# A graph network's building loop: the branch to the general path behind it, adjacency laid out by steps, and a first fifth of the edge codes ahead

## The chip, the cores and the metric

One NeuronCore of a Trainium2 chip runs the whole program. TensorE multiplies, VectorE, ScalarE and GpSimd compute elementwise, SyncE (SP) issues transfers; each engine has its own instruction stream, and they meet through semaphores. The metric is the device time of one execution in microseconds, the median over repeated runs.

## The reference

A graph with 3125 nodes of 64 features and 53125 directed edges, sorted by destination, with one 64-feature vector per edge. `src` and `dst` are inputs, so nothing about the graph is known when the program is built.

```python
# layer 0
h = x @ W.T
s = segment_sum(h[src], dst); cnt = segment_sum(1, dst)
x = layernorm(x + where(cnt > 0, s / max(cnt, 1), 0))
# layer 1, two rounds t, h starts as x
msg_in = concat([h[dst], h[src], e], axis=1)
a = msg_in @ W_msg[t] + b_msg[t]
act = where(deg > 0, segment_sum(a, dst) / max(deg, 1), act)
h = gru_cell(act, h, W_ih[t], W_hh[t], b_ih[t], b_hh[t])
# end
out = layernorm(x + h)
```

The GRU cell has gates r and z (sigmoid) and a candidate (tanh) over 3 x 64 columns of `act @ W_ih + b_ih` and `h @ W_hh + b_hh`.

## The kernel before, in words

The segment sums over `h[src]` are matrix products with the adjacency matrix A: 3125 sources by 3125 destinations, counts in fp16, held in SBUF as 125 partitions by 25 source blocks (`s`) by 3125 destinations (`d`), tile `big`, view `A3`. It is built once and then used by the layer-0 sweep and by both rounds.

**Ahead of the loop.** `dst` and `src` are loaded as 125 rows of 425. VectorE forms a key per edge (block of the source, destination group, source in block; L494 to L504) and GpSimd gathers, from a scratch in DRAM, five windows of keys, one row of 128 per group of 5 destinations (625 groups), and one window of destinations for each 25 destinations (L382, L389). Where a window begins is found by six matmuls (L994) and counted by VectorE (L507 to L515, WINDOWS order). TensorE transposes the windows (L1028, L1033), VectorE cuts the keys into a low and a high code (L539 to L544), and ScalarE writes each code twice side by side in bf16 (`lo2`, `hi2`, L840, L842). TensorE also combines the weights of the two rounds (L999 to L1024) and GpSimd splits the summed biases into three bf16 parts (L394 to L406, with the semaphore `bias_done`).

VectorE checks on the way that the windows hold every edge, that `dst` is sorted without gaps and that x is not too large (`stats`, L522 to L535, L546 to L554). The sum of the checks becomes `flag`; every engine waits for it, loads it into a register and branches: the usual path if it is zero, otherwise a slow general path (not taken with these inputs).

**The building loop** (`build_step`, 12 steps of 250 destinations and one of 125). VectorE makes one-hots of the codes in 6 batches per step (`one_hots`, L565, a pair of instructions per batch, low and high) and of the edge windows (`one_es`, L574). TensorE multiplies low by high one-hots of each group of 5 destinations into PSUM (`adjacency`, L1050), ScalarE moves 4 groups at a time into A3 (`unit`, L847). Between batches TensorE sums edge features (`edge_features`, L1061, from a ring of ten windows that SP, L288, and GpSimd, L419, load), runs the layer-0 sweep over the step before (`gcn_sweep`, L1068, 13 and 12 matmuls), and counts degrees (`degrees`, L1083). `one_hots` of batches 0 and 1 of a step wait only for batches 3 and 4 of the step before, so VectorE runs two batches ahead. x is split into a high part and a rest in fp16: ScalarE writes the high part (L969), GpSimd subtracts it (L450), ScalarE writes the rest (L873), GpSimd adds the high part back (L454).

**After the loop** the layer-0 result is transposed back (`gcn_back`, L1128), normalized, and two rounds of seven tiles follow (`rounds`): a sweep of 25 matmuls over A3 with 500 destinations (`sweep`, L1119), the gates (`dense`) and the GRU arithmetic.

The order on each engine is written out by hand; an engine's instructions run in program order, and a wait stops everything behind it on that engine.

Of the kernel before, what the change touches and what calls it, by code (L numbers as in the profile page):

```python
# [25 lines left out]
N, H, E = 3125, 64, 53125  # L26
P = 125
# [22 lines left out]
MID = 1562.0  # L50
WINDOWS = (5, 0, 1, 2, 3, 4)
UBANK = (0, 1, 2, 3, 6)
# [25 lines left out]
def build(nc, x, src, dst, e, w0, w_msg, b_msg, w_ih, w_hh, b_ih, b_hh, out):  # L78
# [3 lines left out]
    with ctx:  # L82
# [26 lines left out]
        A3 = big[:, :].bitcast(f16)[:, 0:NB * N].rearrange("p (s d) -> p s d", s=NB)  # L109

        def carve(base):

            at = [0]
# [38 lines left out]
        take = carve(big)  # L152
# [15 lines left out]
        found_f = take(6 * EC).rearrange("p (j c) -> p j c", j=6)  # L168
# [8 lines left out]
        stats, bad, bad1 = take(5), take(5), take(1)  # L177
# [5 lines left out]
        bi_in, bh_in = [take(3 * H) for _ in range(2)], [take(3 * H) for _ in range(2)]  # L183
# [6 lines left out]

        iota_n = take(N)
# [8 lines left out]
        maskm1 = take(N)  # L200

# [10 lines left out]
        W_LOADS = 16 * (2 + 2 * 6)  # L212
# [16 lines left out]
        rows_set = sem("rows_set")  # L229
        codes_ready, codes_twice = sem("codes_ready"), sem("codes_twice")  # L230
# [38 lines left out]
        def _(sp):  # L269
# [22 lines left out]
            def usual():  # L292
                with sp.Fori(1, ITS) as it:
                    load_windows(it, 0, SS_SP, True)
                load_windows(ITS, 0, LS, True)

            def general():

                for s in range(SS_SP):
                    sp.wait_ge(e_in[s], 16)  # L300
# [12 lines left out]
            load_windows(0, 0, SS_SP, False)  # L313
            sp.wait_ge(flag_ready, 1)
            bad_inputs = sp.value_load(flag[0:1, 0:1], min_val=0, max_val=5)
            with sp.If(bad_inputs == 0):
                usual()
            with sp.Else():
                general()
# [9 lines left out]
        def _(pool):  # L329
# [43 lines left out]
            for j, total in enumerate((E, E, N, E - N, N * H)):  # L373
                pool.memset(bad[0:1, j:j + 1], float(total)).then_inc(consts, 1)
# [5 lines left out]

            pool.wait_ge(ptrs_ready, 1)
            pool.indirect_dma_start(out=ewin_i[0:P, :], out_offset=None, in_=dst.rearrange("(n o) -> n o", o=1),  # L382
                                    in_offset=bass.IndirectOffsetOnAxis(ap=ptr_i[0:P, 5:6], axis=0)
                                    ).then_inc(ewin_in, 16)
            pool.wait_ge(key_out, 16)
            key_rows = key_dram.rearrange("(n o) -> n o", o=1)
            for j in range(5):
                pool.wait_ge(ptrs_ready, j + 2)
                pool.indirect_dma_start(out=kwin[0:P, j, :], out_offset=None, in_=key_rows,  # L389
                                        in_offset=bass.IndirectOffsetOnAxis(ap=ptr_i[0:P, j:j + 1], axis=0)  # L390
                                        ).then_inc(kwin_in, 16)
            bc = Chain(pool, bias_c)
            tt = nc.gpsimd.tensor_tensor
            bc.done(tt(part_of[0:BR, :], ident[0:BR, 0:3], ident[0:BR, 32:BR], ALU.add))  # L394
            pool.wait_ge(bias_ready, 2)
            bf = bias_f[0:BR, :]
            for k in range(3):
                bc.done(pool.tensor_copy(bpart[k][0:BR, :], bf))
                if k < 2:
                    bc.done(tt(bf, bf, bpart[k][0:BR, :], ALU.subtract))  # L400
            for k in range(3):
                to = bf if k else bsel[0:BR, :]
                bc.done(tt(to, bpart[k][0:BR, :], part_of[0:BR, k:k + 1].to_broadcast([BR, 4 * H]), ALU.mult))
                if k:
                    bc.done(tt(bsel[0:BR, :], bsel[0:BR, :], bf, ALU.add))
# [64 lines left out]
            with pool.Else():  # L470
                general()
# [835 lines left out]
```

## Time and profile before

| | before |
|---|---|
| median of 3 runs | 364.89 us (364.66 to 365.39) |
| profiled execution | 365.72 us |
| its span in the trace | 364.0 us |
| TensorE matmul busy | 305.9 us (84%) |
| VectorE busy | 214.9 us (59%) |
| ScalarE busy | 152.8 us (42%) |
| GpSimd busy | 55.8 us (15%) |

The span is what the trace covers; the rest of the execution lies around it. PE is TensorE's matmul side, PEld its weight loads (which overlap), DVE VectorE, ACT ScalarE, POOL GpSimd, SPq a transfer issue. Busy shares are averages over stages: ahead of 44 us the engines take turns, from 44 to 205 us the building loop runs, and behind it the rounds.

### The profile page before, as it was taken

The page shows a single profiled execution, that of the slowest core. Times are in us where ns is not written, and L with a number is a line of the kernel's source. Part 1 is how long each engine was busy: PE and PEld are TensorE (multiplying, and loading weights), DVE is VectorE, ACT ScalarE, POOL GpSimd, SP SyncE. Part 2 cuts the span into 40 slices and gives each one's busy share as a digit, 9 for nine tenths or more (in the row PEclk, how much of TensorE's full clock was granted, in tenths as well). Part 3 has the DMA queues.
Part 4 walks back from the last instruction along what each step waited for, and adds up shares of the span by engine and source line. Part 5 has one row for each costly group of instructions (what it writes and reads, how often), then busy time and mean ns, then how long its engine had stood idle before and what let it go on. Part 6 is the DMA issues. An engine that isn't in the chain of part 4 may idle for free.

```text
span 364.0 us, 7739 instructions
## 1 busy us (share of the span) xinstructions
PE 305.9 (84%) x2809; PEld 236.0 (65%) x2809; DVE 214.9 (59%) x534; ACT 152.8 (42%) x344; POOL 55.8 (15%) x102
## 2 busy tenths in 40 slices
PE   0476059999999999999999859879999999999840
PEld 0243039988998898989898845446666646666630
DVE  3953793856886678766874198341333353444583
ACT  0213461665666556755776465331222221111421
POOL 6164355011011101111010121111111000000001
PEclk9999999999999999999999757998999999999985
DMA  4342003143334433442432000000000000000022
GB/s 105 84 137 71 0 32 116 31 146 82 123 100 134 123 86 115 117 146 75 129 90 74 2 0 2 2 0 0 2 0 2 0 1 2 0 0 2 0 46 49
DMA packets 24465, 20.24 MB, mean 56 GB/s; under 512 B 9420, under 2 KB 23520, under 8 KB 24428
## 3 DMA queue, kind: packets, MB, share of 16 engines
q1 hardware_dynamic: 18202, 14.68, 14.4%
q0 software_dynamic: 1776, 3.73, 3.4%
q10 hardware_dynamic: 4450, 1.33, 1.6%
q8 instruction: 24, 0.39, 0.4%
q14 instruction: 13, 0.11, 0.1%
HBM read 18.71 MB, written 1.01 MB: 54 GB/s over the span
## 4 chain that ended last, share of the span: by engine, by line
PE 74%; DVE 17%; ACT 3%; issue 2%; DMA 1%; POOL 0%; PEldq 0%; DVEq 0%; ACTq 0%; POOLq 0%
PE PS L1061 18%; PE PS L1119 15%; PE PS L1050 12%; PE PS L1068 9%; PE PS L1165 5%; PE PS L1169 4%; DVE rdeg L565 2%; PE PS L1138 2%; PE PS L1083 2%; DVE work L621 2%; PE PS L1180 2%; PE PS L1154 1%; DMA big<-in_dst 1%; PE PS L1075 1%; DVE work L613 1%
## 5 line engine op out<-in xcount | busy, mean ns | idle before, releaser
L565 DVE TENSOR_TENSOR rdeg<-work 128x1008 bf16<-128x1008 bf16 (+1 forms) x127 | 83.3, 705 | 43.0 <-PE PS L1050 41.7
L847 ACT ACTIVATE big<-PS 128x500 f16<-128x500 f32 (+2 forms) x163 | 84.8, 589 | 55.1 <-PE PS L1050 54.7
L1119 PE MATMUL PS<-big,work 125*128 125x500 f16 (+1 forms) x350 | 70.9, 357 | 0.0
L1061 PE MATMUL PS<-work 128*64 128x25 f32 x1000 | 66.7, 223 | 0.0
L1061 PEld LDWEIGHTS PS<-work 128*64 128x64 f32 x1000 | 64.1, 145 | 2.7 <-issue 0.4
L1119 PEld LDWEIGHTS PS<-big,work 125*128 125x128 f16 x350 | 32.5, 98 | 32.7 <-issue 1.9
L1050 PE MATMUL PS<-rdeg 128*128 128x125 bf16 x401 | 35.0, 230 | 7.8 <-DVE rdeg L565 7.5
L1068 PE MATMUL PS<-big,work 125*128 125x250 f16 (+1 forms) x325 | 39.8, 276 | 0.0
L681 DVE TENSOR_TENSOR work<-work,PS 125x256 f32<-125x256 f32 (+1 forms) x14 | 5.5, 392 | 55.7 <-ACT work L958 55.6
L1050 PEld LDWEIGHTS PS<-rdeg 128*128 128x128 bf16 x401 | 26.1, 103 | 15.7 <-DVE rdeg L565 8.1
L1068 PEld LDWEIGHTS PS<-big,work 125*128 125x128 f16 x325 | 31.2, 102 | 3.1
L419 POOL DMA_DIRECT2D work<-in_edge_attr x24 | 13.1, 544 | 113.6 <-PE PS L1061 112.3
L1165 PE MATMUL PS<-w_he,HE 128*125 128x256 f32 x100 | 30.4, 386 | 0.0
L958 ACT ACTIVATE work<-PS 125x512 f32<-125x512 f32 (+1 forms) x14 | 7.7, 551 | 52.8 <-PE PS L1169 51.3
L1169 PE MATMUL PS<-w_ag,work 128*125 128x192 f32 x100 | 24.8, 330 | 0.0
L1169 PEld LDWEIGHTS PS<-w_ag,work 128*125 128x125 f32 x100 | 19.1, 191 | 3.0
L1165 PEld LDWEIGHTS PS<-w_he,HE 128*125 128x125 f32 x100 | 18.3, 193 | 1.5 <-issue 0.2
L565 DVE TENSOR_TENSOR work<-work 128x1008 bf16<-128x1008 bf16 (+1 forms) x25 | 18.5, 739 | 0.0
L1050 PE MATMUL PS<-work,rdeg 128*128 128x125 bf16 x224 | 17.8, 226 | 0.2 <-DVE work L565 0.2
L468 POOL TENSOR_TENSOR HE<-HE,rdeg 64x500 f32<-64x500 f32 (+1 forms) x7 | 7.9, 1125 | 56.8 <-ACT rdeg L897 56.8
L574 DVE TENSOR_TENSOR work<-work 128x500 f32<-128x500 f32 x25 | 15.8, 672 | 0.0
L1050 PEld LDWEIGHTS PS<-work,rdeg 128*128 128x128 bf16 x224 | 14.4, 101 | 1.1 <-DVE work L565 0.4
(183 smaller groups left out, 306.5 us busy)
## 6 DMA issues: line engine op xcount, KB each, us to landing
work<-in_edge_attr SPq DMA_DIRECT2D x101, 128.0 KB, 2.3
work<-in_edge_attr POOLq DMA_DIRECT2D x24, 128.0 KB, 2.8
X<-in_x ACTq DMA_DIRECT2D x1, 781.2 KB
out<-work SPq DMA_DIRECT2D x1, 500.0 KB
out<-work SPq DMA_DIRECT2D x1, 250.0 KB
big<-in_dst SPq DMA_DIRECT2D x1, 207.5 KB
big<-in_src SPq DMA_DIRECT2D x1, 207.5 KB
key_scratch<-big SPq DMA_DIRECT2D x1, 207.5 KB
```

The source lines that it names most:

```text
L419: pool.dma_start(ering[:, s, :, :], e[bass.ds(at, SWIN), :].rearrange("(p c) f -> p c f", c=SC)).then_inc(e_in[s], 16)
L468: nc.gpsimd.tensor_tensor(HE[H:128, cols], HE[H:128, cols], rdeg[H:128, cols], ALU.mult).then_inc(emean_ready, 1)
L565: v.tensor_tensor(two[:, 0:m, 0:KW].rearrange("p g (k t) -> p g k t", t=2), codes[:, bass.ds(it * SG + first, m), :].unsqueeze(2).to_broad ...
L574: v.tensor_tensor(one_e[:, k:k + 5, :, :], ecode[:, bass.ds(it * SS + k, 5), :].unsqueeze(3).to_broadcast([128, 5, SC, SD]), iota_d.unsque ...
L847: act.activation(A3[:, :, bass.ds(it * STEP + 20 * u, n * GD)].rearrange("p s (g d) -> p s g d", g=n), bank(UBANK[u % 5], n * P).rearrange ...
L958: a.activation(rz[0:P, 0:n, :], gates[:, 0:n, 0:2 * H], ACT.Sigmoid).then_inc(rz_ready, 1)
L1050: ins = mm(bank(UBANK[u % 5])[:, k * P:k * P + P], one_lo[i % 3][:, g - first, :], one_hi[i % 3][:, g - first, 0:P], start=True, stop=True)
L1061: ins = mm(PS[H:128, 5, s * SD:(s + 1) * SD], ering[:, s, c, :], one_e[:, s, c, :], start=(c == 0), stop=(c == SC - 1))
L1068: ins = mm(bank(7, w), xparts[0:P, s, :], A3[0:P, s, bass.ds(i * STEP, w)], start=(s == 0), stop=(s == NB - 1))
L1119: ins = mm(bank(S % 2, w), parts[S // NT][0:P, s, :], A3[0:P, s, TILE * t:TILE * t + w], start=(s == 0), stop=(s == NB - 1))
L1165: mm(PS[0:P, at, lo:lo + 4 * H], own, w_he[r][:, :], start=False, stop=False)
L1169: ins = mm(PS[0:P, at, lo:lo + 3 * H], mean, w_ag[r][:, :], start=False, stop=i % 2 == 1 or i == n - 1)
```

## The change

- The branch on `flag` moves behind the building loop on every engine. The loop, SP's and GpSimd's edge window loads and the split of x run without it; `general()` reloads what the loop has overwritten. The load-time tiles that shared memory with A3 start at word 20000 of it (`LATE`).
- A3 is laid out by steps: within a step of 250 destinations, source block after source block (`a3`, `a3_tile`, `a3_unit`). A round's sweep of 500 destinations reads two runs of 250; the layer-0 sweep reads one run of 250.
- The key chain of VectorE comes ahead of the four instructions that lead to the found matmuls. The start positions of the edge windows are taken after the second found window, in the pointer loop, with a wait for their matmul.
- Only the first key window (125 of 625 groups) is transposed and cut into codes ahead of the loop. The other four are transposed at the end of step 0; VectorE cuts them ahead of step 1, batches 0, 1 and 3, and waits for ScalarE's copies ahead of step 2, batch 0. The checks are spread over steps 3 to 6, and TensorE sums them at the end of step 5.
- ScalarE writes x's high part between the weights of the two rounds. x's square and its sum come in step 2.
- The recurrent weights and the biases are added by GpSimd (eight more instructions in the bias chain) instead of by extra matmuls; the bias rows are loaded three times each (12 loads instead of 4). GpSimd's first window loads and its subtraction of x stand ahead of the bias chain.

```diff
-        A3 = big[:, :].bitcast(f16)[:, 0:NB * N].rearrange("p (s d) -> p s d", s=NB)
+        A3 = big[:, :].bitcast(f16)
+        def a3(it, s, lo, hi):
+            w = min(STEP, N - it * STEP)
+            at = it * NB * STEP + s * w
+            return A3[:, at + lo:at + hi]
+        def a3_tile(t, s):
+            if t == NT - 1:
+                return a3(ITS, s, 0, P)
+            steps = A3[:, 0:ITS * NB * STEP].rearrange("p (i s d) -> p i s d", i=ITS, s=NB)
+            return steps[:, 2 * t:2 * t + 2, s, :]
...
# GpSimd
+            pool.wait_ge(estart_ready, 1)
+            load_windows(0, SS_SP, SS, False)
+            pool.wait_ge(xhigh_ready, 1)
+            nc.gpsimd.tensor_tensor(X0[0:P, :, :], X0[0:P, :, :], xparts[0:P, :, 0:H], ALU.subtract
+                                    ).then_inc(xrest_ready, 1)
+            pool.wait_ge(ewin_in, 16)
+            pool.wait_ge(kwin0_in, 16)
+            pool.wait_ge(kwin_in, 4 * 16)
...
+            pool.wait_ge(w_done, 3)
+            for r in range(2):
+                rows = slice(32 * r, 32 * r + 3)
+                own = w_he[r][0:H, 0:2 * H]
+                bc.done(tt(own, own, wh_in[r][0:H, 0:2 * H], ALU.add))
+                bc.done(tt(bias_f[rows, 0:3 * H], bias_f[rows, 0:3 * H], bi_in[rows, :], ALU.add))
+                bc.done(tt(bias_f[rows, 0:2 * H], bias_f[rows, 0:2 * H], bh_in[rows, 0:2 * H], ALU.add))
+                bc.done(pool.tensor_copy(bias_f[rows, 3 * H:4 * H], bh_in[rows, 2 * H:3 * H]))
...
# VectorE, in the pointer loop
+                if n == 1:
+                    dve.wait_ge(est_t, 1)
+                    v.tensor_copy(estart_i[0:1, :], bank(EST)[0:1, 300:300 + NS]).then_inc(estart_ready, 1)
...
+            def low_codes(groups, from_):
+                ch.done(v.tensor_copy(key_i[:, groups], from_))
+                ch.done(v.tensor_scalar(lo_i[:, groups], key_i[:, groups], 127, None, ALU.bitwise_and))
+                dve.sem_inc(codes_ready, 1)
+            def high_codes(groups):
+                ch.done(v.tensor_scalar(hi_i[:, groups], key_i[:, groups], 7, None, ALU.logical_shift_right))
+                ch.done(v.tensor_tensor(hi_c[:, groups], hi_i[:, groups], gbase[:, groups], ALU.subtract))
+                dve.sem_inc(codes_ready, 1)
             dve.wait_ge(win_t, 1)
+            low_codes(slice(0, P), bank(1, P))
+            high_codes(slice(0, P))
             dve.wait_ge(codes_twice, 2)
+            def checks(it, i):
+                if (it, i) == (1, 0):
+                    dve.wait_ge(win_t, 2)
+                    low_codes(slice(P, 4 * P), bank(7, 3 * P))
+                if (it, i) == (1, 1):
+                    low_codes(slice(4 * P, NG), bank(4)[:, 300:300 + P])
+                if (it, i) == (1, 3):
+                    high_codes(slice(P, NG))
+                if (it, i) == (2, 0):
+                    dve.wait_ge(codes_twice, 5)
+                if (it, i) == (3, 0):
+                    ch.done(v.tensor_scalar(ok_g, hi_c, 0.0, None, ALU.is_ge))
...
+                if (it, i) == (6, 0):
+                    dve.wait_ge(stats_sum, 1)
...
             def build_step(it, ng, ns):
                 for i in range(6):
+                    checks(it, i)
                     one_hots(it, i, ng)
...
# ScalarE
+            def more_codes(it, u):
+                for k, (at, dst2, codes, lo, hi) in enumerate((((1, 4), lo2, lo_i, P, 4 * P), ((1, 6), lo2, lo_i, 4 * P, NG),
+                                                               ((1, 10), hi2, hi_c, P, NG))):
+                    if (it, u) == at:
+                        act.wait_ge(codes_ready, 3 + k)
+                        act.activation(dst2[:, lo:hi, :], codes[:, lo:hi].unsqueeze(2).to_broadcast([128, hi - lo, 2]),
+                                       ACT.Copy).then_inc(codes_twice, 1)
+                if (it, u) == (2, 6):
+                    act.wait_ge(x_whole, 1)
+                    act.activation(xsq[0:P, :, :], X0[0:P, :, :], ACT.Square, accum_out=xsum[0:P, :]).then_inc(xsq_ready, 1)
...
# TensorE, end of build_step
+                if it == 0:
+                    pe.wait_ge(kwin_in, 4 * 16)
+                    key_windows(1, 4, bank(7))
+                    key_windows(4, 5, bank(4)[:, 300:300 + P]).then_inc(win_t, 1)
+                if it == 5:
+                    pe.wait_ge(stats_ready, 1)
+                    mm(bank(4, 512, 1)[:, 300:305], ones[:, 0:1], stats, start=True, stop=True).then_inc(stats_sum, 1)
...
# TensorE, main; the other engines in the same way
+            build_step(0, SG, SS, False)
+            pe.wait_ge(parts_ready, 1)
+            for it in range(1, ITS):
+                build_step(it, SG, SS, True)
+            build_step(ITS, LG, LS, True)
+            pe.wait_ge(unit_free, 5 + SU * ITS + LU)
+            pe.wait_ge(esum_free, ITS + 2)
+            pe.wait_ge(bias_done, 1)
             pe.wait_ge(flag_ready, 1)
             bad_inputs = pe.value_load(flag[0:1, 0:1], min_val=0, max_val=5)
             with pe.If(bad_inputs == 0):
-                usual()
+                rounds(False)
```

## Rows read from the trace of the kernel before

**Rows 1.** The chain that ended last, its shares of the span by engine.
```profile
PE 74%; DVE 17%; ACT 3%; issue 2%; DMA 1%; POOL 0%; PEldq 0%; DVEq 0%; ACTq 0%; POOLq 0%
```
**Rows 2.** Busy time by stretch (length, busy by engine, PEclk, DMA share, GB/s).
```profile
43.88:52.77 8.89, 3.06 (x24) 2.29 (x25) 8.89 (x11) 5.12 (x8) 4.63 (x3) 1.00 0.10 30
52.77:64.70 11.93, 11.93 (x109) 11.45 (x109) 5.14 (x8) 3.45 (x7) 6.85 (x3) 1.00 0.32 93
...
77.20:89.00 11.80, 11.77 (x167) 10.64 (x166) 8.74 (x14) 7.62 (x17) 1.07 (x2) 1.00 0.37 113
```
**Rows 3.** Timeline, 6 to 24 us (start, duration, engine, line, operation, [idle before, releaser]).
```profile
6.70 0.39 DVE L488 TENSOR_SCALAR big<-big 125x425 f16<-125x425 f32 x1
...
7.83 1.00 DVE L491 SCALAR_TENSOR_TENSOR big<-big 125x750 f16<-125x750 f32 x1
...
8.57 0.28 ACTq L821 DMA_DIRECT2D X<-in_x  x1
...
12.73 0.60 DVE L504 SCALAR_TENSOR_TENSOR big<-big 125x425 f32<-125x425 f32 x1
...
20.27 1.23 POOL L389 DMA_INDIRECT big<-key_scratch,big  x1 [4.01 <-DVE big L515]
...
23.04 0.43 DVE L521 CAST big<-big 125x512 f32<-125x512 int32 x1 [2.62 <-DMA big<-in_dst,big]
```
**Rows 4.** Timeline, 25 to 43 us.
```profile
25.62 1.11 PE L1028 MATMUL PS<-ident,big 125*128 125x125 f32 x4
...
28.74 0.95 PE L1017 MATMUL PS<-big 128*128 128x192 f32 x2
...
31.90 1.30 PE L1033 MATMUL PS<-ident,big 125*128 125x125 f32 x5
...
33.00 0.67 POOL L400 TENSOR_TENSOR big<-big 35x256 f32<-35x256 f32 x1
...
36.80 0.68 DVE L539 CAST big<-PS 128x500 int32<-128x500 f32 x1
...
37.51 0.29 DVE L540 CAST big<-PS 128x125 int32<-128x125 f32 x1
37.83 0.60 DVE L541 TENSOR_SCALAR big<-big 128x625 int32<-128x625 int32 x1
...
39.36 1.25 ACT L840 ACTIVATE work<-big 128x1250 bf16<-128x1250 int32 x1 [4.54 <-DVEq L543]
...
42.50 0.14 DVE L554 CAST flag<-big 1x1 int32<-1x1 f32 x1
```
**Rows 5.** Timeline, 43 to 60 us; the second row is one of the first row's five.
```profile
43.88 5.88 DVE L565 TENSOR_TENSOR rdeg<-work 128x1008 bf16<-128x1008 bf16 x5 [1.24 <-PEq L1230]
...
45.66 3.50 DVE L565 TENSOR_TENSOR rdeg<-work 128x1008 bf16<-128x1008 bf16 x1
...
45.17 3.46 POOL L450 TENSOR_TENSOR X<-X,work 125x1600 f32<-125x1600 f32 x1 [5.65 <-ACT work L969]
...
53.63 5.78 POOL L454 TENSOR_TENSOR X<-X,work 125x1600 f32<-125x1600 f32 x1 [3.84 <-ACT work L873]
```
**Rows 6.** Timeline, steps 1 to 3 of the building loop.
```profile
66.95 2.42 PE L1068 MATMUL PS<-big,work 125*128 125x250 f16 x13
...
79.61 1.55 PE L1068 MATMUL PS<-big,work 125*128 125x250 f16 x13
...
86.66 1.28 DVE L565 TENSOR_TENSOR rdeg<-work 128x1008 bf16<-128x1008 bf16 x2 [1.22 <-PE PS L1050]
...
87.24 0.60 ACT L847 ACTIVATE big<-PS 128x500 f16<-128x500 f32 x1
...
90.19 1.39 PE L1050 MATMUL PS<-rdeg 128*128 128x125 bf16 x16
```
**Rows 7.** Timeline, the first work behind the loop.
```profile
204.85 4.89 PE L1128 MATMUL PS<-ident,HE 64*125 64x64 f32 x24 [0.41 <-issue]
```

More of the change, by code:

```diff
@@ L182, in build @@
         bm_in = [take(1) for _ in range(2)]
-        bi_in, bh_in = [take(3 * H) for _ in range(2)], [take(3 * H) for _ in range(2)]
+        bi_in, bh_in = take(3 * H), take(3 * H)
         wmt = [take(4 * H) for _ in range(2)]
@@ L189, in build @@
         bsel = take(4 * H)
+        take = carve(big)
         iota_n = take(N)
@@ L1003, in _, with weights @@
                 ins.then_inc(wt_ready, 1)
+            pe.wait_ge(ptrs_ready, 1)
+            mm(bank(EST)[0:1, 300:300 + NS], ptr_f[0:P, 5:6], ident[0:P, 0:P], start=True, stop=True).then_inc(est_t, 1)
             pe.wait_ge(wt_copied, 2)
             nc.tensor.transpose(bank(6, H), w0_in[0:H, :], ident[0:H, 0:H]).then_inc(w0t_ready, 1)
-            pe.wait_ge(ptrs_ready, 6)
-            pe.wait_ge(estart_ready, 1)
-            for r in range(2):
+            pe.wait_ge(w_done, 1)
+            def weights(r):
+                rows = slice(32 * r, 32 * r + 3)
@@ L1023, in _ @@
-                mm(bank(5)[rows, 3 * H:4 * H], ones[0:1, 0:3], bh_in[r][0:1, 2 * H:3 * H], start=True, stop=True
-                   ).then_inc(wp_ready, 1)
-                if r == 0:
-                    pe.wait_ge(ewin_ready, 1)
-                    for c in range(SC):
-                        ins = nc.tensor.transpose(bank(2)[:, c * NS:(c + 1) * NS],
-                                                  ewin_f[0:P, :].rearrange("p (e c) -> p e c", c=SC)[:, :, c], ident[0:P, 0:P])
-                    ins.then_inc(ewin_t, 1)
@@ L1031, in _ @@
-            pe.wait_ge(kwin_in, 5 * 16)
-            for j in range(5):
-                ins = nc.tensor.transpose(bank(j // 4)[:, (j % 4) * P:(j % 4) * P + P], kwin[0:P, j, :], ident[0:P, 0:P])
-            ins.then_inc(win_t, 1)
-            pe.wait_ge(stats_ready, 1)
-            mm(bank(3, 5, 1), ones[:, 0:1], stats, start=True, stop=True).then_inc(stats_sum, 1)
+                    pe.wait_ge(w_done, 2)
+                mm(bank(6, 3 * H), wmt[r][:, 0:2 * H], wi_in[r], start=True, stop=True)
@@ new lines, in weights, with key_windows @@
+                mm(bank(7)[:, 0:3 * H], wmt[r][:, 2 * H:4 * H], wi_in[r], start=True, stop=True)
+                mm(bank(7)[rows, 3 * H:6 * H], bm3[r], wi_in[r], start=True, stop=True).then_inc(wp_ready, 1)
+            def key_windows(first, end, at):
+                for j in range(first, end):
+                    ins = nc.tensor.transpose(at[:, (j - first) * P:(j - first) * P + P], kwin[0:P, j, :], ident[0:P, 0:P])
+                return ins
+            weights(0)
+            pe.wait_ge(ewin_ready, 1)
@@ new lines, in _ @@
+            pe.wait_ge(ptrs_ready, 3)
+            for c in range(SC):
+                ins = nc.tensor.transpose(bank(0)[:, c * NS:(c + 1) * NS],
+                                          ewin_f[0:P, :].rearrange("p (e c) -> p e c", c=SC)[:, :, c], ident[0:P, 0:P])
+            ins.then_inc(ewin_t, 1)
+            weights(1)
+            pe.wait_ge(ptrs_ready, 4)
+            pe.wait_ge(kwin0_in, 16)
+            key_windows(0, 1, bank(1)).then_inc(win_t, 1)
+            pe.wait_ge(w_done, 3)
```

302 lines of the change are left out of this document (152 added, 150 removed).

## The prediction

> **What bounds the kernel now.** I read the chain that ended last first: 74% TensorE, 17% VectorE [rows 1]. TensorE is the bound of the body, so a second of work saved on another engine is worth nothing there. Then the busy times by stretch [rows 2]. In the building loop a settled step, 77.20 to 89.00, takes 11.80 us and TensorE is busy for 11.77 of it; VectorE has 3 us to spare, ScalarE 4. The first step is different: from 43.88 to 52.77 VectorE is busy all the time and TensorE for 3.06 us of 8.89, then TensorE is busy without a gap for 11.93 us. The change leaves matmul work of the loop and of the rounds alone. What it can win is the time ahead of 43.88, which is a serial chain through VectorE, DMA, TensorE and ScalarE; so the timeline of that stretch is the third view [rows 3, 4], and the start of the loop the fourth [rows 5].
>
> **The start of the loop, moved ahead.** Before, the chain is: key ready 13.33, found windows, gather of the edge codes' destinations landed at 23.04 (VectorE waits 2.62 us for that DMA), both halves of the weights, all five key windows transposed (31.90), statistics, codes, flag at 42.64, branch, first one-hot at 43.88 [rows 3, 4]. In the new order:
> - The key chain comes ahead of four instructions that ran from 6.70 to 8.83 [rows 3], so key is ready 2.1 us sooner, at 11.3. The found matmuls start later for it, at 11.3 + 2.1 = 13.4, still about when VectorE reads them. The start positions of the edge windows come after two pointers instead of six, less a new wait of VectorE for their matmul, which stands behind the weight transposes: SP's window loads begin some 2 us sooner.
> - The gather of destinations does not get the 2 us. x is issued at 8.57 by a queue where an issue costs 0.28 us [rows 3]; eight more bias loads stand ahead of it, 8 x 0.28 = 2.2 us and a little for the first ones, so about 11.0. The key write was issued right behind 13.33 and its first reader (L389) could go only at 20.27; both it and the gather seem to be held by x. I move what is behind x by 2.4 us: destinations at 25.4, and 0.6 more because the edge windows start sooner and share the engines: 26.0. The first key gather, 20.27 + 2.4 = 22.7, lands before it is wanted.
> - From there: cast 0.43, four transposes 1.11, three weight matmuls for r=1 (one of 192 columns, two records, took 0.95 with its tail; I take 0.75 each), one key transpose 0.3: 30.0. Casts, mask, shift and subtraction of 125 columns at 0.25 to 0.3 each, ScalarE's two copies at 0.4 each (1.25 for 1250 elements, of which 250 remain) behind its copies of the r=1 weights: 31.9 [rows 3, 4]. The statistics, the flag and the branch are gone from here.
>
> So the loop starts at 31.9 instead of 43.88: **minus 12.0**. Both ends: 29.3 if the gathers are not held behind x, 35.5 if x and the windows hold them for three more.
>
> The Trainium skill says (DMA: Bandwidth & Descriptors, Issuing engines are not separate DMA queues) that transfers started by several engines run on the same 16 DMA engines and interleave. Interleaving freely, the key write would land some 2 us after its issue and the gather near 20, and the start would be about 29.3; the wait of L521 and the late L389 agree with sharing but not with a fair share, so I keep 31.9.
>
> **The first step.** GpSimd's subtraction of x (3.46 us) is now ahead of the flag, but it stands behind five gathers (1.23 each and a gap, 1.5) from 22.7 and two window issues, so it comes near 31.5 and meets the one-hots again. Before it did too: one one-hot of 0.62 took 3.50 us beside it [rows 5]. That cost stays, near 2.6. New beside the one-hots is the bias chain: 7 us before, its first subtraction 0.67 [rows 4], and eight small instructions more, some 10.5 us, in which VectorE has about eight builds to make. A VectorE scalar operation of 625 took 0.60 beside that chain; I take 0.2 us per build: **plus 1.5**. Ends: 0, as x's addition (L454) shows, where GpSimd was the one that stretched, 5.78 instead of 3.46 [rows 5], and plus 4, if each build waits for a whole GpSimd instruction. SP's and GpSimd's later window loads wait for used slots, not for the flag, and stay as they were.
>
> The Trainium skill (GPSIMD Engine Reference, Specifications) has GpSimd share its SBUF interfaces with VectorE, with contention where a VectorE instruction has two SBUF inputs, as a one-hot has. The 3.50 us row agrees, the 5.78 row says the loser may be GpSimd; by the rule alone the term would be at its upper end.
>
> **Work moved into the loop.** Four key windows are transposed at the end of step 0 on TensorE, which is the bound there: 5 took 1.30, so **plus 1.05**. In its old place TensorE waited for statistics right after, so nothing was paid.
>
> The next is the largest new cost. At step 1, batch 0, VectorE waits for the last of those transposes before it builds. Until now it had two batches of step 1 built during step 0's edge matmuls, and TensorE went from step to step without a gap. Queued behind the wait are the codes (cast of 375 from PSUM 0.55, between 0.29 and 0.68; mask 0.4 from L541), batch 0 (a pair is 1.28), codes of the last 125 (0.55), batch 1 (1.28) [rows 4, 6]. TensorE gets batch 0 at 2.35 us, batch 1 at 4.2 and is through with it at 5.2 us, where without a wait both take 1.84: **plus 3.4**. Bounds: 2.3, if only the first wait is exposed, and 4.5.
>
> TensorE runs slow all through step 0: thirteen sweep matmuls took 2.42 us at 66.95 and 1.55 at 79.61 [rows 6], the lower and the higher of its two rates (1.2 and 2.4 GHz), though the granted clock column has 1.00 in both stretches. It rose in the first sweep, behind unbroken work. The sweep now comes after a gap, and I take two more us of slow work, worth half: **plus 0.8** (0 to 2.5).
>
> At step 2, batch 0, VectorE waits for ScalarE's third code copy, placed ahead of unit 10 of step 1. ScalarE's unit 9 ends at 87.84, the copy of 1000 elements takes 1.0, and TensorE wants batch 0 at 90.19, one step on [rows 6]: the first pair is ready at 90.2, the second at 91.5 where it is wanted at 90.6: **plus 0.85** (0 to 1.5). The rest of the checks: at most 1.4 us of VectorE ahead of a batch, where it is idle 1.22 us before batch 1 alone [rows 6]; ahead of batch 3 the cover is 1.1 us, so **plus 0.3** once (0 to 1.5). ScalarE's square of x (1.5) has the 4 us per step that ScalarE is idle [rows 2]: nothing. The old cover is gone if VectorE slips by over a microsecond per half step.
>
> **The branch.** Register load and branch took 42.64 to 43.88, 1.24 us [rows 4, 5]. It is off the front (counted above) and now stands between the last evacuation and the back transposes at 204.85 [rows 7], on all engines at once: **plus 1.15** (0.7 to 2).
>
> **The layout.** Adjacency by steps makes the moving operand of the rounds two runs of 250 instead of 500, and one sweep operand 250 straight. Same elements, same instructions: 0. No row shows an operand broken in two in the rounds; the nearest is the sweep operand of 250 at 1.55 us for thirteen [rows 6]. Ends minus 1 and plus 3.
>
> **Sum.** -12.0 + 1.5 + 1.05 + 3.4 + 0.8 + 0.85 + 0.3 + 1.15 = -2.95. The profiled execution took 365.72 (span 364.0, 1.7 around it), so 362.8 profiled; the median of the three runs is 364.89, 0.83 less than it, so **361.9**.
>
> **Rivals.**
> - A, the start gives more: key and gathers get through beside x, start at 29.3, GpSimd's subtraction is then over before the builds, so neither collision costs (minus 2.6, minus 1.5), and TensorE pays 1 less at step 1. -2.95 - 2.6 - 2.6 - 1.5 - 1.0 = -10.6 at the most; I take 357.5 for half of these coming true. For: all of these loads are independent. Against: L389 sat until 20.27.
> - B, slower: TensorE's rate doesn't rise in step 1, because the sweep comes in pieces between waits on VectorE. Eighty edge matmuls, three batches and the degrees took 11.93 at the low rate; three more batches (3) and the 25 sweep matmuls (2.42 / 13 each, 4.7) make 19.6 for a step of 11.8: plus 8, 370. It is slower than before from 3 us of lost gain on, six us of slow work. For: it took until the sweep at 66.95 even without gaps. Against: once the codes are there the sweep's thirteen and twelve follow within 6 us of unbroken work.
> - C, the gathers land late: the start at 35 or later eats the gain; 364.9, about no change.
> - D, the layout slows sweeps: plus 3, 364.9 too.
>
> **Chances.** Forecast 0.6, A 0.18, B 0.08, C and D 0.14. Forecast alone 359.5 to 364.2. The range reaches to A and to C: 358.0 to 365.3. A difference under 0.2% (0.7 us) cannot be told from none: faster (below 364.2) 0.77, within 0.10, slower (above 365.6) 0.13.
>
> **What would show it.** The first one-hot near 31.9, and which of destinations, weights or codes VectorE waits for just ahead. One-hots of over 0.7 us beside GpSimd. Four transposes at the end of step 0, then TensorE idle for VectorE twice, together 3.4 us. Thirteen sweep matmuls of step 1 between 1.55 and 2.7 us. At step 2 a VectorE wait for ScalarE. Steps of 11.80 from then on; a gap of over a microsecond after the loop. I am wrong if the start is outside 29 to 35.5, if TensorE stays slow into step 2, or if the rounds' length changes by over 2 us.

## The result: 368.05 us, slower than before

The changed kernel took 368.05 us (median of 20 runs, 364.38 to 369.92) against 364.67 for the kernel before (20 runs, 363.85 to 365.59): ratio 1.0093, 95% interval 1.0074 to 1.0111. I had said 361.9 and a range up to 365.3. So the sign is wrong and the time is outside the range. The profiled execution is the slowest of the twenty, 369.92 us with a span of 368.2; it is set here against the profiled execution of before (365.72, span 364.0), so its account explains 4.2 us where the medians differ by 3.4. Ratios leave out executions over 1.5% above the fastest of their kernel, here this one.

The chain that ended last answers [rows 1]; below it is the page's row of TensorE's granted clock in 40 slices:

```profile
PE 69%; DVE 15%; DMA 6%; ACT 3%; ACTq 3%; issue 2%; POOL 0%; DVEq 0%
```
```profile
PEclk9997555799999989999999856998999999999985
```

A DMA has 6% of the chain, where it had 1%. The page's row by line says which: x. The clock row can't be set against the 1.00 of [rows 2]: matmuls ran at the low rate in step 0 of the kernel before too (109 of them in 11.93 us there, 107 in 11.59 here), whatever its column says.

The timeline of the changed kernel, 11 to 37 us, against [rows 3, 4] (start, duration, engine, line, operation, [idle before, what ended it]):

```profile
11.02 0.28 ACTq L904 DMA_DIRECT2D X<-in_x  x1
...
17.87 1.22 POOL L434 DMA_INDIRECT big<-key_scratch,big  x1 [0.57 <-DMA key_scratch<-big]
...
20.10 5.98 SPq L315 DMA_DIRECT2D work<-in_edge_attr  x8
...
25.08 0.43 DVE L571 CAST big<-big 125x512 f32<-125x512 int32 x1 [2.72 <-DMA big<-in_dst,big]
...
30.00 0.29 DVE L586 TENSOR_TENSOR big<-big 128x125 f32<-128x125 int32 x1
...
33.44 1.54 ACT L923 ACTIVATE work<-X 125x1600 f16<-125x1600 f32 x1 [11.86 <-DMA X<-in_x]
...
35.06 3.02 POOL L440 TENSOR_TENSOR X<-X,work 125x1600 f32<-125x1600 f32 x1 [8.71 <-ACT work L923]
...
36.32 0.40 ACT L928 ACTIVATE work<-big 128x250 bf16<-128x250 f32 x1
36.76 1.86 DVE L638 TENSOR_TENSOR rdeg<-work 128x1008 bf16<-128x1008 bf16 x1 [6.46 <-ACT work L928]
```

Everything that I had followed was in time: destinations at 25.08 (I had 26.0), codes cut at 30.3 (30.0). But ScalarE sat 11.86 us on x, at its copy of x's high half, and behind that copy stand the weight copies of r=1 and both code copies. VectorE idled 6.46 us for the last code copy. The loop began at 36.76, not 31.9.

The body of the loop, by stretch (length, busy by engine, granted clock, DMA share, GB/s), against [rows 2]. The stretches are the one-hots' head start, the rest of step 0, step 1, and step 2:

```profile
36.76:46.53 9.77, 4.01 (x32) 3.05 (x32) 9.77 (x12) 4.93 (x8) 9.02 (x12) 0.50 0.00 2
46.53:58.12 11.59, 11.59 (x107) 11.30 (x107) 2.98 (x3) 3.03 (x7) 9.50 (x11) 0.50 0.32 93
58.12:77.40 19.28, 15.94 (x171) 13.48 (x170) 12.55 (x23) 9.05 (x20) 1.96 (x4) 0.70 0.16 45
77.40:89.60 12.20, 11.88 (x166) 10.66 (x166) 11.35 (x20) 8.96 (x20) 1.11 (x3) 1.00 0.41 124
```

Step 1 is long for two reasons in one row: TensorE is idle for 3.3 us of it and, at a mean clock of 0.70, slow in most of the rest. A second place is not in this view but in the waits of the loop (waiting line, what ended it, total us, times, longest):

```profile
DVE rdeg L638 <- ACT work L928: 6.5, 1, 6.5
DVE big L626 <- PE PS L1211: 6.1, 1, 6.1
DVE rdeg L638 <- ACT work L937: 5.1, 1, 5.1
```

The first is the start, the third the wait of step 2 that I had counted. The second, in step 6, I had not. In the timeline there:

```profile
125.13 0.19 PE L1211 MATMUL PS<-big,ones 128*1 128x5 f32 x2
...
127.11 0.63 PE L1145 MATMUL PS<-rdeg 128*128 128x125 bf16 x8 [1.78 <-DVE rdeg L638]
...
128.30 1.02 PE L1145 MATMUL PS<-rdeg 128*128 128x125 bf16 x8 [0.56 <-DVE rdeg L638]
...
129.11 2.49 PE L1163 MATMUL PS<-big,work 125*128 125x250 f16 x13
```

TensorE sends the sum of the statistics (the summed checks) as the last thing of step 5, and VectorE waits for it ahead of the first one-hot of step 6, so its lead of two batches is gone. TensorE then idles 1.78 and 0.56 us, and the granted clock is at its lower level (1.2 GHz) from 127.5 to 130.9: the thirteen sweep matmuls, 1.55 us at full clock [rows 6], took 2.49. Step 6 took 15.42 us instead of 11.80.

Each step is taken from the degree count that ends the one before to its own. After less before, the account closes (us):

| part | predicted | measured |
|---|---|---|
| first one-hot (43.88 before) | -12.0 | -7.12 |
| step 0 from the first one-hot on | +1.5 | -0.07 |
| step 1 with the four transposes | +5.25 | +6.27 |
| step 2 | +0.85 | +0.36 |
| step 3 | +0.3 | +0.22 |
| step 6 | none | +3.6 |
| branch | +1.15 | +1.17 |
| rounds and end | 0 | -0.14 |
| sum | -2.95 | +4.3 |

The profiled executions differ by 4.20; the rest is rounding and the ends of the span. The parts that hang on the clock, in steps 1 and 6, are those of this one execution.

### The profile page after: what moved, and what is told of

Read it like the earlier page. It is cut to its first block, busy times and chain, and to the rows that moved or that the text cites. A ratio compares the mean times of both kernels' runs of the same rounds, so it can differ in the third digit from the quotient of the medians.

```text
span 368.2 us, 7715 instructions
## 1 busy us (share of the span) xinstructions
PE 303.4 (82%) x2781; PEld 234.6 (64%) x2781; DVE 214.4 (58%) x538; ACT 152.0 (41%) x348; POOL 60.3 (16%) x110
## 4 chain that ended last, share of the span: by engine, by line
PE 69%; DVE 15%; DMA 6%; ACT 3%; ACTq 3%; issue 2%; POOL 0%; DVEq 0%
PE PS L1156 17%; PE PS L1223 15%; PE PS L1145 11%; PE PS L1163 9%; DMA X<-in_x 6%; PE PS L1269 5%; DVE rdeg L638 4%; PE PS L1273 4%; PE PS L1242 2%; PE PS L1284 2%; DVE work L695 1%; PE PS L1258 1%; PE PS L1178 1%; PE PS L1170 1%; DVE work L687 1%
## 5 line engine op out<-in xcount | busy, mean ns | idle before, releaser
L946 ACT ACTIVATE big<-PS 128x500 f16<-128x500 f32 (+2 forms) x163 | 83.6, 574 | 63.5 <-PE PS L1145 63.2
L638 DVE TENSOR_TENSOR rdeg<-work 128x1008 bf16<-128x1008 bf16 (+1 forms) x127 | 82.8, 704 | 34.6 <-PE PS L1145 22.4
L1223 PEld LDWEIGHTS PS<-big,work 125*128 125x128 f16 x350 | 32.3, 98 | 32.9 <-issue 1.9
L1163 PE MATMUL PS<-big,work 125*128 125x250 f16 (+1 forms) x325 | 42.3, 286 | 0.0
L1163 PEld LDWEIGHTS PS<-big,work 125*128 125x128 f16 x325 | 32.6, 107 | 4.2
L647 DVE TENSOR_TENSOR work<-work 128x500 f32<-128x500 f32 x25 | 16.3, 692 | 0.0
```

What stands on the lines that cost most here:

```text
L638: v.tensor_tensor(two[:, 0:m, 0:KW].rearrange("p g (k t) -> p g k t", t=2), codes[:, bass.ds(it * SG + first, m), :].unsqueeze(2).to_broad ...
L647: v.tensor_tensor(one_e[:, k:k + 5, :, :], ecode[:, bass.ds(it * SS + k, 5), :].unsqueeze(3).to_broadcast([128, 5, SC, SD]), iota_d.unsque ...
L946: act.activation(a3_unit(it, u, n), bank(UBANK[u % 5], n * P).rearrange("p (g s d) -> p s g d", g=n, d=GD), ACT.Copy).then_inc(unit_free, 1)
L1163: ins = mm(bank(7, w), xparts[0:P, s, :], a3(i, s, 0, w)[0:P], start=(s == 0), stop=(s == NB - 1))
L1223: ins = mm(bank(S % 2, w), parts[S // NT][0:P, s, :], a3_tile(t, s)[0:P], start=(s == 0), stop=(s == NB - 1))
```

## The experiments

The theory: two things that I missed, x's landing ahead of ScalarE's code copies (4.9 us) and the wait in step 6 (3.6 us), turned the sign. The rival: the price is the codes moved into step 1, so that the change loses whatever the start does.

**ScalarE's copy of x moved behind the code copies.**

```
-                if r == 0:
-                    act.wait_ge(x_in, 16)
-                    act.activation(xparts..., X0..., ACT.Copy).then_inc(xhigh_ready, 1)
...
             # both code copies
+            act.wait_ge(x_in, 16)
+            act.activation(xparts..., X0..., ACT.Copy).then_inc(xhigh_ready, 1)
```

> The changed kernel with one move: ScalarE's copy of x's high part, which waits for x, stands behind the weight copies of round 1 and the two code copies instead of ahead of them. Theory (x's late landing, 33.4 us, holds ScalarE and through it the codes): the first one-hot starts at 31 to 32 instead of 36.76, the first evacuations wait for x's copy a little, and the time falls by 3 to 5 us, to 363 to 365. Rival (VectorE or TensorE is late by itself, x only seems to hold them): the first one-hot stays above 35 and the time within 1 us of the changed kernel's 368. A second rival: the start moves, but x's rest then stops ScalarE at unit 6 of step 0 and gives most of it back: start near 31.5, time above 366.5.

Measured 364.15 us (361.79 to 368.18, 10 runs), ratio to before 0.9989 [0.9963, 1.0015]. The first one-hot came at 31.1, 5.7 us earlier: both as the theory had them. Not all of the start's gain stayed, as the timeline of step 1 shows:

```profile
54.37 4.46 DVE L638 TENSOR_TENSOR rdeg<-work 128x1008 bf16<-128x1008 bf16 x3
...
58.30 1.02 PE L1144 MATMUL PS<-rdeg 128*128 128x125 bf16 x8 [3.44 <-DVE rdeg L638]
```

GpSimd's addition of x ran from 54.09 to 57.10 and lay on the builds (one-hots) that VectorE owed TensorE: three took 4.46 us instead of about 1.9, and TensorE's second gap grew from 0.84 to 3.44.

**VectorE's wait for the sums, two batches later.**

```
-                if (it, i) == (6, 0):
+                if (it, i) == (6, 2):
                     dve.wait_ge(stats_sum, 1)
```

> The changed kernel with VectorE's wait for the summed checks moved from ahead of batch 0 of step 6 to ahead of batch 2. Theory (the wait at batch 0 takes VectorE's lead of two batches, so TensorE idles 1.78 and 0.56 us and then its clock falls for 3.4 us): step 6 goes back to 11.8 us from 15.4, TensorE idles for VectorE nowhere there, no granted clock below 1.00 between 70 and 205 us, time 3 to 3.7 us lower. Rival (the fall of the clock near 127 us is not tied to that gap): the step gains 2.3 us only and the low rate comes back in some executions.

Measured 365.44 us (362.13 to 365.82, 10 runs), ratio 0.9998 [0.9973, 1.0024]. Its timeline at the end of step 5:

```profile
124.49 0.19 PE L1211 MATMUL PS<-big,ones 128*1 128x5 f32 x2
...
124.62 1.31 PE L1145 MATMUL PS<-rdeg 128*128 128x125 bf16 x16
124.72 0.15 DVE L626 TENSOR_TENSOR big<-PS,big 1x5 f32<-1x5 f32 x1 [2.39 <-PE PS L1211]
...
125.76 1.57 PE L1163 MATMUL PS<-big,work 125*128 125x250 f16 x13
```

TensorE goes from the sums to the next sixteen adjacency matmuls with no gap (the two batches were built), and the sweep has the full rate. Step 6 is 11.79 us. The other traces agree: step 6 takes 15.1 to 16.5 us in the four kernels that keep the wait at batch 0 and 11.8 in the six that have it at batch 2. By the medians the move is worth 2.6 us, where I had expected 3 to 3.7; by the ratios to before, each on its own chip, 3.5.

**The codes of step 1 asked for later.**

```
-                if (it, i) == (1, 0):      # four key windows
-                if (it, i) == (1, 1):      # the last 125
+                if (it, i) == (1, 2):      # both
...
-                if (it, i) == (2, 0):      # wait for the code copies
+                if (it, i) == (2, 3):
```

> The changed kernel with the later edge codes cut later: VectorE's wait for the four key windows and both low-code cuts ahead of batch 2 of step 1 instead of batches 0 and 1, and its wait for ScalarE's copies ahead of batch 3 of step 2 instead of batch 0. Theory (waits placed ahead of batches 0 and 1 take VectorE's lead): TensorE goes from step 0 to step 1 and from 1 to 2 without the 2.5, 0.84 and 0.32 us of idle time; the rate rises earlier by about those 3 us, worth 1 to 1.5 us more: time 4 to 5 us lower, 363.5. Rival (the rate rises where the sweep of step 1 ends its thirteenth matmul whatever stands ahead): 3.5 lower. Rival 2 (the layer-0 sweep, which waits for the key windows' bank, waits instead): under 2 us lower.

Four executions took 369.69, 371.07, 364.0 and 371.32 us. One is near the 363.5 that I had expected and three are above the changed kernel's median, so the total decides nothing, but the gain did not come reliably. The trace is of the first. In it the gap moved instead of going away:

```profile
66.13 0.63 PE L1145 MATMUL PS<-rdeg 128*128 128x125 bf16 x8 [1.67 <-DVE rdeg L638]
```

and by windows, step 1 and step 2:

```profile
57.44:76.64 19.20, 17.53 (x171) 15.89 (x170) 11.27 (x20) 9.56 (x21) 2.77 (x5) 0.68 0.26 69
76.64:90.47 13.83, 13.83 (x168) 12.41 (x166) 10.14 (x17) 8.70 (x20) 0.56 (x2) 0.81 0.24 65
```

The clock had risen at 61.5; behind the gap of 1.67 us it fell at 68.3 and stayed low for 13.7 us, into step 2. There TensorE is busy without a break (13.83 of 13.83) and still needs 2.0 us more than a step at full rate. In this execution the gap cost its length and the rate after it; a kernel below has a longer gap without that.

**The three together.** The edit is the sum of the three above.

> The three moves together (x's high part late, the summed checks two batches later, the later codes two batches later). If the three losses are separate places of one timeline they add: 4 + 3.5 + 4.5 = 12 us below the changed kernel, near 356, and 8 below the kernel before. If the front gain is given back in step 0 (ScalarE held by x), 359 to 360.

Measured 363.47 us (361.64 to 364.49, 10 runs), ratio 0.9962 [0.994, 0.9983]: 7 us above the 356 that adding them up had given, and outside the 359 to 360 of the other case. In step 1:

```profile
56.25 3.33 POOL L497 TENSOR_TENSOR X<-X,work 125x1600 f32<-125x1600 f32 x1
...
56.63 3.23 DVE L585 TENSOR_SCALAR big<-big 128x500 int32<-128x500 int32 x1
...
62.06 1.02 PE L1144 MATMUL PS<-rdeg 128*128 128x125 bf16 x8 [5.19 <-DVE rdeg L638]
```

The shift of the codes, 0.41 us elsewhere, took 3.23 beside GpSimd's addition, and TensorE waited 5.19 us. Step 1 came to 25.4 us instead of 19.6, which ate the 5.7 us of the earlier start.

**SP's window loads held until x has landed.**

```
+            sp.wait_ge(x_in, 16)
             # SP's first eight window loads
```

> The changed kernel, with SP's first eight edge window loads waiting for x to have landed. Theory (x's many small packets are starved by those windows, 128 KB each, and by the key gathers; in the changed kernel x moved 346 to 355 packets per us until the windows came and 24 to 120 after): x lands near 24 to 25 instead of 33.4, ScalarE no longer waits for it for 11.9 us, first one-hot at 30.5 to 32, the windows land by 36, ahead of their use; time 4 to 6 us under the changed kernel's 368. Rival (x's own 3125 small packets take that long behind the key write, or the gathers starve it): x lands after 30 and the time moves by less than 1.5.

Measured 364.35 us (363.3 to 365.4, 10 runs), ratio 0.9998 [0.998, 1.0017]. Its timeline:

```profile
27.85 1.54 ACT L924 ACTIVATE work<-X 125x1600 f16<-125x1600 f32 x1 [6.28 <-DMA X<-in_x]
...
31.17 4.98 DVE L639 TENSOR_TENSOR rdeg<-work 128x1008 bf16<-128x1008 bf16 x5 [1.64 <-ACT work L929]
```

x lands at 27.8 instead of 33.4, with no change of the instructions but one wait, and the loop starts at 31.2. So the window loads' share is shown: 5.6 us. The packets (256 bytes each) that x's queue q10 moved in one us show what else held it; q1 is SP's queue. In the changed kernel, in the one us from 15, from 19 and from 22 on (packets, MB, share of the 16 DMA engines):

```profile
q1 hardware_dynamic: 28, 0.05, 25.6%
q10 hardware_dynamic: 29, 0.01, 3.3%
...
q10 hardware_dynamic: 355, 0.09, 39.9%
...
q1 hardware_dynamic: 141, 0.13, 52.2%
q10 hardware_dynamic: 24, 0.01, 3.2%
```

It had 29 to 97 packets per us from 14 to 17 us, while the key write ran, 331 to 355 from 17 to 21, and 24 to 210 from 21 to 33, with SP's windows, GpSimd's windows and the key gathers beside it. My expectation above, 346 to 355 until the windows came and 24 to 120 after, overlooks the first dip and has the upper end too low. Here, with the windows held, two dips are left: 26 to 91 from 14 to 17 us and 29 to 160 from 21 to 24. At 354 per us each would be 2 to 3 us shorter, which is an estimate and more than makes up the 3 us by which x still lands later than I had expected. Neither the key write nor the gathers were moved in any run, so their part is read from the trace and not shown by a change. The total fell by 3.7 us, a little short of the 4 to 6 expected.

**The layout alone.** The kernel before with the adjacency laid out by steps (the new access helpers) and nothing else.

> The kernel before with nothing but the adjacency laid out by steps. Theory (the layout is free): ratio 1.000 within its interval, the rounds' sweep matmuls at 217 ns as before, a settled step within 0.02 of 11.80. Rival (an operand of two runs of 250, or the other write stride of ScalarE, costs or gives): plus or minus 1 us or more, seen in the sweeps' spacing or in the evacuations' 589 ns.

Measured 364.24 us (362.94 to 364.89, 10 runs), ratio 0.9987 [0.9969, 1.0005]. Steps of 11.79 us as before. Rival D falls.

**Both missed terms put back.** First with the wait of the window loads:

```
+            sp.wait_ge(x_in, 16)
...
-                if (it, i) == (6, 0):
+                if (it, i) == (6, 2):
```

> The changed kernel with both of the terms that the prediction missed put back: SP's first window loads wait for x, and VectorE's wait for the statistics' sums stands ahead of step 6, batch 2 instead of batch 0. Theory (the two misses, x late and the wait in step 6, explain the result between them): first one-hot near 31.2, step 1 still about 19, step 6 of 11.8 us, no low rate around 125; the two single runs brought 3.7 and 2.6 us against the changed kernel's median of 368.05, so 361.5 to 362.5, the sum that was predicted (361.9). Rival (the two gains are one and the same, a matter of where the rate falls, and don't add): 364 to 365, no faster than either alone. Second rival (what x no longer costs, the one-hots lose beside GpSimd as x comes nearer to them): first one-hot at 31.2 but the degrees of step 0 later than 51.7, 363 to 364.

Measured 360.26 us (358.74 to 361.45, 6 runs), ratio 0.9874 [0.9851, 0.9896]. Then with ScalarE's x copy late instead:

> The changed kernel with ScalarE's x-high copy behind the weight and code copies, and VectorE's wait for the statistics' sums ahead of step 6, batch 2. Window loads as in the changed kernel, so x lands at 33.4 again and only ScalarE's queue is mended. Theory: first one-hot 31.1, step 1 about 21.7 (GpSimd's addition of x falls into VectorE's builds), step 6 of 11.8; the single runs brought 3.9 and 2.6 us: 361 to 362.5. If GpSimd's addition in step 1 costs what the two rows of the single run say (2.2 us), this kernel is 0 to 2 us above the one that holds the windows behind x. Rival (not additive): 364 to 365.

Measured 360.12 us (359.35 to 360.87, 5 runs), ratio 0.9862 [0.9843, 0.9882]. With either remedy for the late x, and the wait of step 6 moved, the change wins 4.9 to 5.1 us against 365.17 on the same chip: the rival that the codes in step 1 turn the sign falls, though they are the largest price that the change pays by design (4.9 us here, with the four transposes). The two kernels end alike by different ways. In the second, GpSimd's subtraction begins after the first builds and is itself the one that is stretched (7.30 us), the bias chain comes behind it, VectorE runs undisturbed, and step 0 takes 17.8 us from the first one-hot to its degrees instead of 20.6; the addition of x then falls on step 1, which takes 22.1 instead of 18.1. So GpSimd's work costs 2.8 us in step 0 (the end of the subtraction and the bias chain together) and 4.0 in step 1, with what the clock adds, where it lies on builds that TensorE waits for. No run separates the pass over x from the chain. The first kernel's step 1 still holds the gaps that I had forecast:

```profile
56.18 1.00 PE L1146 MATMUL PS<-rdeg 128*128 128x125 bf16 x8 [2.50 <-issue]
...
58.01 1.02 PE L1146 MATMUL PS<-rdeg 128*128 128x125 bf16 x8 [0.84 <-DVE rdeg L639]
```

**The gaps closed.** The late x copy and the late wait for the sums, and in step 1 VectorE only casts the four key windows out of PSUM ahead of batch 2; masks and high codes come later, and GpSimd adds x back in step 0, ahead of its bias chain.

```
+                if (it, i) == (1, 2):
+                    ...  .then_inc(keys_read, 1)    # casts of all key windows
+                if (it, i) == (1, 4):      # masks of the low codes
+                if (it, i) == (2, 0):      # high codes
-                if (it, i) == (2, 0):
+                if (it, i) == (2, 3):      # wait for the code copies
-                        pe.wait_ge(codes_ready, 3)
+                        pe.wait_ge(keys_read, 1)
...
 # GpSimd: x added back in step 0; bias chain behind the window loads of step 1
 # ScalarE's later code copies: (1, 6), (1, 10), (2, 1) for (1, 4), (1, 6), (1, 10)
 # checks (3, 3) -> (3, 5), (4, 3) -> (4, 5)
```

> A version built from the losses seen: x's high part behind the code copies; VectorE only reads the four key windows out of PSUM ahead of step 1 batch 2, masks ahead of batch 4, high codes ahead of step 2 batch 0, and waits for the copies ahead of step 2 batch 3; checks at batches 0 and 5; summed checks read at step 6 batch 2; GpSimd adds x back in step 0 and makes the bias chain after the window loads of step 1. Theory (the lost time is TensorE's gaps and the clock that falls after them): start 31, no TensorE gap for VectorE above 0.7 us from step 1 on, no low rate between its rise in step 1 and the loop's end, span near 354 to 356, time 356 to 358. Rival (the low rate comes back without gaps, as it depends on more than gaps): a step of 13.5 or more somewhere, time 359 to 363.

Measured 352.74 us (351.58 to 355.71, 4 runs), ratio to before 0.9705 [0.965, 0.976]: faster than both kernels, and 3 us below what I had expected. Its windows for step 0 in two parts, step 1 and step 2:

```profile
30.70:37.80 7.10, 3.71 (x39) 3.37 (x39) 7.10 (x12) 4.16 (x7) 2.54 (x1) 1.00 0.08 23
37.80:46.18 8.38, 6.11 (x95) 5.62 (x94) 6.75 (x7) 2.97 (x5) 6.73 (x2) 0.86 0.40 116
46.18:60.06 13.88, 13.88 (x171) 12.79 (x170) 11.43 (x18) 9.28 (x22) 11.23 (x16) 0.84 0.23 65
60.06:75.01 14.95, 12.17 (x169) 10.48 (x166) 14.36 (x20) 9.96 (x21) 8.46 (x11) 1.00 0.33 96
```

In step 1 TensorE is busy for 13.88 of 13.88 us: no gap, where the changed kernel had 3.3 us of them, and the whole step costs 2.1 us over a settled one instead of 7.7. What is left has moved to step 2, where TensorE idles 2.8 us:

```profile
62.28 0.63 PE L1149 MATMUL PS<-rdeg 128*128 128x125 bf16 x8 [0.83 <-ACT big L950]
...
68.17 0.63 PE L1149 MATMUL PS<-rdeg 128*128 128x125 bf16 x8 [1.95 <-DVE rdeg L643]
68.73 2.34 PE L1160 MATMUL PS<-work 128*64 128x25 f32 x37
```

I had expected no gap above 0.7. The bias chain is beside VectorE there (POOL busy for 8.46), but the high codes have moved to the same step as well; which of them makes the gap was not tested. Behind 1.95 us of idle time the rate did not fall: 37 edge matmuls took 2.34 us, as at full rate, the clock column stays at 1.00, and the step after it took 11.79. So a gap of this length in mid loop is not enough for the low rate.

Step 0, 15.5 us from the first one-hot to its degrees, is where this kernel gains most beside the start. In this execution GpSimd's subtraction of x is the one that is stretched (8.16 us), TensorE runs from 33.81 to 43.2 with one gap of 0.29, and from about 37 on it has the full rate. The profiled execution of the next kernel, whose loop is the same, has it the other way: x's subtraction takes 3.27 us, a one-hot is stretched, TensorE has gaps of 3.13 and 1.35 us ahead of the edge matmuls and the low rate in them, and step 0 takes 20.6 us. The first line is of this kernel, the second of the next:

```profile
37.40 2.51 PE L1160 MATMUL PS<-work 128*64 128x25 f32 x40
...
41.74 4.46 PE L1139 MATMUL PS<-work 128*64 128x25 f32 x40
```

So the two profiled executions differ by 5.1 us in a step that is the same in both, and the median of four is to be read with that.

**The same without the branch.** The flag's register load, the branch and the general path are left out on every engine.

> The same version with the flag's branch and the general path left out (the flag is computed and nobody reads it; inputs that need the general path would come out wrong). Theory (the branch now costs its 1.17 us between the loop and the back transposes): the gap there goes back from 1.6 to 0.4 us and the time is 1.0 to 1.3 lower than gaps_closed. Rival (it hid behind ScalarE's last evacuations or the rounds' first chain): within 0.3.

Measured 353.69 us (352.19 to 354.47, 4 runs), ratio 0.9693 [0.9656, 0.973]. Inconclusive as a total, where I had expected 1.0 to 1.3 us less: the scatter of either kernel is over 2 us, more than the edit is worth. The gap itself can be read. The first lines are of the kernel without the branch, the next of the one with it:

```profile
194.65 0.40 PE L1161 MATMUL PS<-onesb,work 128*125 128x1 bf16 x4
...
195.45 2.95 PE L1215 MATMUL PS<-ident,HE 64*125 64x64 f32 x21 [0.41 <-issue]
```
```profile
189.35 0.40 PE L1182 MATMUL PS<-onesb,work 128*125 128x1 bf16 x4
...
191.32 1.93 PE L1236 MATMUL PS<-ident,HE 64*125 64x64 f32 x8 [1.56 <-issue]
```

From the degrees to the back transposes it is 0.80 and 1.97 us: the branch is 1.17 us of that path.

## Why the prediction was wrong, step by step

- **The start: wrong by 4.9 us, and the main miss.** I took key write and gather to be held behind x and moved them by x's delay; x itself got no landing time. It was the other way: the gather of destinations landed about as early as I had said while x was still 8 us from landing, and the first key gather was issued at 17.87, not 22.7. In the kernel before, the key write, issued at 13.36, moved its first packets only at 17.5, with x at 354 per us until then, so my reading held there; in the changed kernel it was issued 0.4 us behind x and had ended by 17.5. The Trainium skill (DMA: Bandwidth & Descriptors, Issuing engines are not separate DMA queues) says that all transfers interleave whoever starts them. The changed kernel's trace agrees with it, and shows the other side too: x, in small packets, is the one that others' loads slow. So I didn't see that x's copy stands ahead of r=1's weights and of the codes on ScalarE. In the kernel before, ScalarE read x first at 33.28 and copied it behind the flag at 43.55, when it had long landed; the change moved a wait for it onto the path. That wait was in the diff, and I had named everything that ScalarE does there but this.
- **Step 0's collisions: +1.5 predicted, -0.07 measured, by two misses that cancel.** I had x's subtraction near 31.5, as large a cost as before (2.6). It came at 35.06, 1.7 us ahead of the late first one-hot, and only its end lay on that: 1.86 us instead of 0.62, so 1.2, where the kernel before lost 2.9 (3.50 for 0.62, [rows 5]). The bias chain did cost: beside it the two one-hots of the edge windows (L647, in the kernel before L574) took 1.80 us instead of 1.26, and the five one-hots behind them 4.29 instead of 3.17.

```profile
42.29 1.80 DVE L647 TENSOR_TENSOR work<-work 128x500 f32<-128x500 f32 x2
...
50.27 1.26 DVE L574 TENSOR_TENSOR work<-work 128x500 f32<-128x500 f32 x2
```

The first line is of the changed kernel, the second of the one before. With the four one-hots ahead of them the chain took some 2.4 us of VectorE, 0.2 to 0.3 per build, as I had taken; part of it lies behind the last build that TensorE waits for. The Trainium skill (GPSIMD Engine Reference, Specifications) has VectorE instructions with two SBUF inputs contend with GpSimd. The trace agrees, but not with my upper bound, in which each build waits for a whole GpSimd instruction (0.57 to 0.98 us here).

- **Step 1: right in mechanism, 1.0 short.** Idle times of 2.50 and 0.84 us were forecast as 3.4 together. The rest is the rate: it rose at 69.5, near the end of the second sweep (2.92 and 2.28 us for the two), which makes 1.9 us where I had taken 0.8. (My terms for batch 0, 0.55, 0.4 and 1.28, add up to 2.23 and not to the 2.35 written.) In the kernel with both terms put back the step costs 4.85 over before, the forecast 5.25.
- **Step 2: 0.36, forecast 0.85; step 3: 0.22, forecast 0.3.** The wait for ScalarE is there, 5.07 us of VectorE's idle time and 0.32 of TensorE's.
- **Step 6: missed, +3.6.** In my list of checks I had weighed VectorE's work (1.4 us ahead of a batch) and not its wait. I had the mechanism in hand at step 1, where I wrote that VectorE's two batches of lead are lost by a wait at batch 0; the wait of (6, 0) is of the same form, for a result that TensorE sends at the very end of the step before.
- **Branch 1.17 (1.15) and layout 0 (0)**: as forecast.
- Of the rivals none came as I had told it. C ended nearest: a late start that eats the gain; but I had the gathers late, and it was x. B's step 1 of 19.6 us matches the 19.55 measured by accident: B had no gaps in it and the low rate throughout, the trace has 3.3 us of gaps and a rate that rose at 69.5. Half of A's terms would be 358.1, not 357.5.

With both missed terms put back, the profiled execution is 7.0 us below before's where I had forecast 2.95: the start at 31.2 rather than 31.9 gives 0.7, step 0 1.5, steps 1 to 3 1.0, the rest lies behind the loop. The median of 360.26 is 1.6 below my 361.9.

## What to carry to other kernels

When a load's first reader moves up in an in-order queue, give that load a landing time of its own and look at what stands behind its reader; a transfer in small packets that used to have all the time can be the last to land once large loads start earlier. A wait placed at the first batch of a loop's step costs the lead that the producer had built, however little work it guards; two batches later it was free. Read gaps of the bound engine together with the granted clock behind them: in two places here 1.7 to 2.3 us of gaps were followed by another 1.3 to 2 us of loss by slow matmuls, in a third 1.95 us by none.

## What the runs showed that I had not expected

- After gaps of 1.67 us (codes asked for later) and 1.78 and 0.56 us (changed kernel, step 6) the granted clock fell for 13.7 and 3.4 us; after 1.95 us (gaps closed, step 2) it did not, though it had fallen in the same kernel in a gap of 2.27 us at the end of step 0. What decides is open. The changed kernel's scatter (364.4 to 369.9, before 363.85 to 365.59) is wider than before's; that the place where the clock falls makes it was not tested.
- VectorE and GpSimd: whichever runs on, one is stretched, and not always the same. A VectorE shift with one input of integers went from 0.41 to 3.23 us; in the same kernel GpSimd's subtraction took 8.84 us, 3.46 in [rows 5]:

```profile
34.93 8.84 POOL L440 TENSOR_TENSOR X<-X,work 125x1600 f32<-125x1600 f32 x1 [8.38 <-ACT work L928]
```

- x (800 KB, 3125 packets) had landed but for 14 packets by 20.75 us in the kernel before, 12.2 after its issue, and whole by 22.75. It needed 22.4 us from issue to reader in the changed one, with the key write, the window loads of 128 KB and the five gathers beside it.
